# Six running sums placed between VectorE's other operations, and their places read group by group

## The diff under test

The list of VectorE's steps in a cosine pass no longer has the six sums in a row; they stand between the other operations, with only the fourth and fifth side by side. The read of places becomes a step of its own: it reads three words for one group in each turn, where before nine words for three groups were read ahead of every third turn. This holds for VectorE in all five passes and for TensorE in the cosine passes.

```diff
-            with eng.Fori(0, rounds) as t:
-                for k in range(ring):
-                    if table is not None and k % PART == 0:
-                        known = read(t * ring + (start + k + wanted), PART)
                     for off, step in steps:
                         g = start + k + off
+                        if step is READ:
+                            known = off, read(t * ring + g, 1)
+                            continue
                         at = At(t + g // ring, g % ring, ring)
-                        if table is not None and off == wanted:
-                            at.known = known[k % PART * table[1]:(k % PART + 1) * table[1]]
+                        if table is not None and off == known[0]:
+                            at.known = known[1]
                         step(at)
...
                 if ps_.kind == PLAIN:
-                    run_pass(dve, [(1, one_hots)] + direct, places, -1, blocks=blocks)
+                    run_pass(dve, [(1, one_hots), (-1, READ)] + direct, places, blocks=blocks)
...
-                    run_pass(dve, [(1, one_hots), (0, messages)] + direct, places, -1, blocks=blocks)
+                    run_pass(dve, [(1, one_hots), (-1, READ), (0, messages)] + direct, places, blocks=blocks)
                 else:
 
-                    steps = [(0, multiply), (0, dot_products), (0, scores), (-1, group_maxima), (-1, new_maxima), (-1, rises),
-                             (-1, one_hots), (-1, less_maxima)] + [(-2, sum_of(j)) for j in range(ITEMS)] + [(-1, messages)]
-                    run_pass(dve, steps, places, -2, blocks=blocks)
+                    steps = [(0, multiply), (0, dot_products), (0, scores), (-1, group_maxima), (-2, READ), (-1, new_maxima),
+                             (-2, sum_of(0)), (-1, rises), (-2, sum_of(1)), (-1, one_hots), (-2, sum_of(2)), (-1, less_maxima),
+                             (-2, sum_of(3)), (-2, sum_of(4)), (-1, messages), (-2, sum_of(5))]
+                    run_pass(dve, steps, places, blocks=blocks)
...
-                    run_pass(pe, [(-2, sums_per_item), (-1, maxima_of_edges), (0, spread_scores), (2, rows_of_destinations)],
-                             places, 2, blocks=blocks)
+                    run_pass(pe, [(-2, sums_per_item), (2, READ), (-1, maxima_of_edges), (0, spread_scores), (2, rows_of_destinations)],
+                             places, blocks=blocks)
```

More of the change, by code:

```diff
@@ L395, in place_at, with run_pass @@
             return one.with_bounds(min_val=0, max_val=(pl.banks - 1) * 512 + (PER_BANK - 1) * ROW)
-        def run_pass(eng, steps, table=None, wanted=0, count=NG, ring=RING, blocks=None):
+        READ = "read the places of the group's six items"
+        def run_pass(eng, steps, table=None, count=NG, ring=RING, blocks=None):
             low, high = min(o for o, _ in steps), max(o for o, _ in steps)
@@ L419, in edge @@
             def edge(turns):
-                base = max(turns.start + wanted, 0)
-                n = min(turns.stop - 1 + wanted, count - 1) - base + 1
-                known = read(base, n) if table is not None and n > 0 else ()
+                known = None, ()
                 for i in turns:
@@ L427, in edge @@
                         if 0 <= g < count:
+                            if step is READ:
+                                known = off, read(g, 1)
+                                continue
                             at = At(g // ring, g % ring, ring)
-                            if table is not None and off == wanted:
-                                at.known = known[(g - base) * table[1]:(g - base + 1) * table[1]]
+                            if table is not None and off == known[0]:
+                                at.known = known[1]
                             step(at)
+            known = None, ()
             ahead = range(-high, start)
```

## The program it belongs to

```python
norm = jnp.sqrt(jnp.sum(h * h, axis=-1, keepdims=True))
nh = h / jnp.maximum(norm, EPS)
cos = jnp.sum(nh[src] * nh[dst], axis=-1)
e = beta * cos
m = jax.ops.segment_max(e, dst, num_segments=n_nodes)
ee = jnp.exp(e - m[dst])
den = jax.ops.segment_sum(ee, dst, num_segments=n_nodes)
p = ee / den[dst]
out = jax.ops.segment_sum(h[src] * p[:, None], dst, num_segments=n_nodes)
```

## Where the time went without the edit

| What | Value |
|---|---|
| Median time of the runs | 13076.26 us |
| Span of the profiled execution | 13068.2 us |
| PE busy | 7030.0 us (54%) |
| PE weight load busy | 6097.2 us (47%) |
| DVE (VectorE) busy | 6606.0 us (51%) |
| ACT (ScalarE) busy | 2688.0 us (21%) |
| POOL (GpSimd) busy | 9428.7 us (72%) |
| L1191, the sums of the cosine passes | 3324 of them, mean 281 ns |

### One profiled run, no edit

The page is one execution under the profiler, slowest core; times in us unless marked ns, Lnnn a source line. Parts: engine busy times, 40 slices in busy tenths (PEclk is TensorE's granted clock), DMA queues, the critical chain, the costliest instruction groups (busy, mean ns, idle before and its releaser), DMA issues.

```text
span 13068.2 us, 166377 instructions
## 1 busy us (share of the span) xinstructions
PE 7030.0 (54%) x35086; PEld 6097.2 (47%) x35140; DVE 6606.0 (51%) x18630; ACT 2688.0 (21%) x7299; POOL 9428.7 (72%) x9933
## 2 busy tenths in 40 slices
PE   7430000433333688888888888884444444333333
PEld 2230000333333688888778888873333333333333
DVE  6991000444444677777777777773333333333333
ACT  0000000000000355555455555540000000000000
POOL 4777776777777677777676676656777776777777
PEclk6555555555555555555555555555555555555555
DMA  1001001111111222222322222232222222111112
GB/s 35 5 5 20 5 5 36 27 27 27 27 27 27 40 53 52 52 52 52 49 57 60 60 61 57 60 50 43 49 50 50 49 50 48 27 27 27 27 27 26
DMA packets 428999, 499.47 MB, mean 38 GB/s; under 512 B 235856, under 2 KB 245584, under 8 KB 416816
## 3 DMA queue, kind: packets, MB, share of 16 engines
q0 software_dynamic: 317504, 279.59, 14.1%
q1 hardware_dynamic: 97090, 214.09, 4.7%
q10 hardware_dynamic: 14316, 4.81, 0.2%
HBM read 397.49 MB, written 94.54 MB: 38 GB/s over the span
## 4 chain that ended last, share of the span: by engine, by line
POOL 42%; DVE 25%; issue 22%; DVEq 5%; PE 3%; DMA 1%; ACT 1%; POOLq 1%; SPq 0%; ACTq 0%; PEldq 0%
POOL Z L668 35%; POOL bins_dst L644 7%; DVE pay_d L1191 6%; DVE ps L1140 4%; DVEq L1191 2%; DVE ps L1131 2%; DVE prod L1126 2%; DVE pd L1073 2%; DVE Z L1116 1%; DVEq L410 1%; DVE Z L1179 1%; DVE run L1150 1%; PE ps L1464 1%; PE ps L1462 1%; DVE ps L1068 1%
## 5 line engine op out<-in xcount | busy, mean ns | idle before, releaser
L668 POOL DMA_INDIRECT Z<-table,idx x4986 | 4704.2, 943 | 1844.2 <-issue 1483.5
L1543 PE MATMUL ps<-Z 128*128 128x65 f32 x9972 | 2323.7, 420 | 3708.1 <-DVE Z L1179 1326.8
L1543 PEld LDWEIGHTS ps<-Z 128*128 128x128 f32 x9972 | 2186.7, 329 | 3977.3 <-issue 2873.1
L1344 DVE SCALAR_TENSOR_TENSOR pay_d<-pay_d,ps 128x65 f32 x4986 | 1108.7, 222 | 2520.2 <-PE ps L1543 1703.0
L668 POOL DMA_INDIRECT Z<-table_a,idx x1662 | 1568.1, 944 | 599.9 <-issue 589.5
L644 POOL DMA_INDIRECT bins_dst<-slot_d x1612 | 1572.8, 976 | 563.6 <-issue 490.3
L668 POOL DMA_INDIRECT Z<-table_b,idx x1662 | 1567.9, 943 | 551.2 <-issue 551.2
L1530 PE MATMUL ps<-Z 128*128 128x65 f32 x6648 | 1531.3, 418 | 37.6 <-DVE Z L1179 29.3
L1497 PE MATMUL ps<-pay_d,Z 128*128 x6648 | 1532.9, 421 | 31.1 <-ACT Z L726 31.1
L1530 PEld LDWEIGHTS ps<-Z 128*128 128x128 f32 x6648 | 1468.1, 331 | 112.0 <-DVE Z L1179 59.1
L1497 PEld LDWEIGHTS ps<-pay_d,Z 128*128 128x128 f32 x6648 | 1485.8, 333 | 31.6 <-issue 31.4
(11 more groups left out here) (245 smaller groups left out, 7841.5 us busy)
## 6 DMA issues: line engine op xcount, KB each, us to landing
pay_d<-locals_ SPq DMA_DIRECT2D x92, 1152.0 KB
Z<-table,idx POOLq DMA_INDIRECT x4986
table_b<-pay_d SPq DMA_DIRECT2D x192, 256.0 KB, 2.4
Z<-table_a,idx POOLq DMA_INDIRECT x1662
Z<-table_b,idx POOLq DMA_INDIRECT x1662
bins_dst<-slot_d POOLq DMA_INDIRECT x1612
table_a<-kept SPq DMA_DIRECT2D x94, 256.0 KB, 2.2
slot_d<-pay_d SPq DMA_DIRECT2D x62, 91.0 KB, 1.9
```

The costliest lines, as they stand in the source:

```text
L668: nc.gpsimd.indirect_dma_start(rows[:, at.slot, j, 0:width], None, ps_.table, bass.IndirectOffsetOnAxis(ap=idx[:, at.slot, j:j + 1], axis= ...
L1344: v.scalar_tensor_tensor(out=of_block, in0=of_block, scalar=1.0, in1=p_pair[:, at.two, j * ROW:(j + 1) * ROW], op0=ALU.mult, op1=ALU.add). ...
L1543: last = mm(p_pair[:, at.two, j * ROW:(j + 1) * ROW], hot_d[:, at.three, j, :], given, start=True, stop=True)
```

## A guess before measuring

POOL, at 7.67 us a cosine group, was taken to become the limit. About 80 us from the first cosine pass and 145 us from the second were to give 12850 us, between 12790 and 12940 us, faster with chance 0.92.

## Timing with the edit

New time over old: 0.9849, so faster.

The changed kernel takes 12877.7 us (median of four runs, 12876.4 to 12879.03) against 13075.11 us before: a ratio of 0.9849, 95% interval 0.9838 to 0.9861, 197 us less.

What follows compares the result with a forecast made beforehand.

Steps and rivals of the forecast that it cites:

- VectorE held POOL up before: Cosine passes: POOL waits for VectorE's messages, VectorE being delayed by its sums' waits and its read of nine words.
- Four of the sums' five waits of 0.2 us would go: VectorE's sums in a cosine group: the change fills four of five waits, about 0.8 us a group.
- VectorE's turn (6.0 us) and TensorE's (6.6 us): Time each engine would need for a cosine group after the change, both under POOL's 7.67 us.
- POOL would become the limit: Cosine passes after the change: POOL's 7.67 us a group sets the pace, block work using the rest.
- POOL's pace of 1.278 us a gather: Pace where POOL alone rules, taken as 1900/1487; 7.67 us a group of six gathers, 4248 us for 3324 gathers.
- The paces of the cosine passes: Before the change, one gather every 1.330 us in the first pass and 1.388 us in the second, about 4517 us together.
- 270 us: The most that could be won in the two cosine passes, from 4517 us down to 4248 us at POOL's own pace.
- 80 and 145 us: Gain expected from the first and from the second cosine pass.
- The way to slower: Reads cost about 2 us whatever their length, stopping VectorE and TensorE over 1 us every group: near 13350 us; slower 0.05.
- The other passes would not move: Passes other than the two cosine ones already run at POOL's pace, and their reads stay hidden.

## Looking back

### Why the prediction was right, and which of its steps were not

The prediction was 12850 us, between 12790 and 12940 us, and faster; the kernel took 12877.7 us against 13075.1 us (ratio 0.9849).

**The main cause is that VectorE no longer stops for its register read.** Before, it loaded nine words ahead of every third group, which took 2.07 us and left VectorE idle for some 1.8 us, 234 us over the two cosine passes and up to 274 us with the cases that the profile puts down to TensorE. Now it loads three words a group, 0.75 us, while the group maximum of 0.95 us runs, and the operation behind that starts no later than it did (0.16 us of idle time, 0.17 us before). With only VectorE's reads changed and the sums left in a row the kernel took 12894.6 us, a ratio of 0.9862 (0.9846 to 0.9879); the changed kernel's 0.9849 (0.9838 to 0.9861) is not clear of it, so by the times alone the new order of the sums need add nothing to the changed reads. In the profiled executions it shortens the second pass by 16 to 18 us and the first by nothing. With the new order of the sums alone the kernel took 12984.3 us, 0.9919. With the changed kernel's read moved from the maximum to the top of the turn, 12973.0 us, 0.9923: the sums' order was then all that was left of the gain.

Point by point:

- VectorE held POOL up before: right. Without the sixth gather of each group the kernel before still took 0.9986 of its time, so POOL was not the limit, and changing VectorE's reads alone brought 0.9862.
- Four of the sums' five waits of 0.2 us would go: right. The waits fell from 545 to 131 us over the cosine passes. What they were worth was not: 0.8 us a group were taken off VectorE's turn for them, more than the read's 1.8 us in three groups, yet with both engines' reads changed and the sums in a row the two passes were 178 us shorter, and with the sums spread alone 101 us. The step that failed is that VectorE's turn (6.0 us) and TensorE's (6.6 us) were each held against POOL's pace, as if neither waited for the other. With the sums spread and the reads left as they were, the first sum came earlier in the second pass and then waited for TensorE, 145 us in 2000 us, while the sums' own waits fell by 186 us.
- POOL would become the limit: right in the first pass, wrong in the second. Leaving out one gather of six in the changed kernel shortened the first pass by 118 us and the second by 12 us. By the waits, TensorE, which also multiplies the finished blocks in the second pass, and VectorE's block work set the pace there: the six turns of a block took 45.80 us, 7.63 us a group, where POOL needs 7.49 us, and VectorE waited 219 us of 1900 us for TensorE's sums. The two halves of the change don't add up (178 and 101 us, together 194 us) because in the first pass each alone already reaches POOL's pace: 2117 us with the reads, 2120 us with the sums, 2117 us with both, from 2194 us.
- POOL's pace of 1.278 us a gather was mis-sized. The window that it was read from held one pause of 45.0 us between two passes; (1900 - 45)/1487 = 1.247 us, which is what the first cosine pass reached. The paces of the cosine passes were mis-sized too. The window of the first, 4900 to 7000 us, went past the start of the second pass at 6552.95 us, and inside the pass a gather came every 1.283 us, not 1.330. The window of the second, 7150 to 9250 us, went past its last multiply at 8809.7 us, and inside the pass a gather came every 1.337 us, not 1.388. By the paces inside the passes about 1662 x (1.283 + 1.337 - 2 x 1.247) = 209 us were to be won, an estimate, not 270. All three paces were read too slow, so that their differences lost most of the error, which is luck; 80 and 145 us were forecast for the passes, 77 and 117 us came.
- The way to slower, a read that costs about 2 us whatever its length, did not occur: nine words took 2.07 us and three 0.75 us, 0.22 us for each further word. Its condition for TensorE was wrong as well: with the sums in a row and TensorE's reads left at nine words (2.17 us) the gain was the same as with both engines' reads changed (0.9862 against 0.9866).
- The other passes would not move: right. From 2300 to 4300 us, in the first layer's pass, POOL issued 1603 gathers before and 1602 after.

The sums' waits do not fit a statement of the Trainium skill. Its page "VectorE: DVE Perf Modes", section "The DRAIN you can't avoid", measured eight copies with a semaphore after each as no slower than with one after the last. Here a sum of 0.28 us that waits for the sum just ahead of it stands idle for about 0.2 us, 2769 times over the cosine passes before; with other operations between four of the five pairs 562 such waits are left. The measurement decides for this chain of short operations, each of which waits for the one before. No run took the wait away and left the order, so what part of the 0.2 us the wait itself costs is open.

### What to carry to other kernels

A load of registers is not counted as busy time, but the operation behind it waits until it is done: find it as idle time with no releaser, or with one that ended for another group, look up its length on the engine's queue, and put it right behind an operation that runs longer than the load, in pieces short enough to fit. Between dependent short operations put independent ones, but ask first whether the engine that feeds the first of them is ready that early. Before a pace is taken from a window, see that the window lies inside one stage and holds no pause.

### What the runs showed of the hardware that was not expected

- A register load grows with its words: 0.75 us for three and 2.07 us for nine on VectorE, 0.77 and 2.17 us on TensorE. Cut in three, the nine words take 2.25 us, so that cutting alone saves nothing.
- Where it stands decides its price: three words under a maximum of 0.95 us showed nothing, at the top of the turn up to 436 us in 554 groups. On TensorE, 2.17 us every third turn cost nothing that could be measured with the sums in a row.
- A wait that one engine gives up can come back on another: with the sums spread out, 186 us of waits between sums turned into 145 us of waits for TensorE in the same length of the second pass.
